# In the last expert pass, tiles with the rows of the first twelve token tiles run first, and their results are summed among the last tiles

**Profile.** The page is one execution under the profiler, slowest core; times in us unless marked ns, Lnnn a source line. Parts: engine busy times, 40 slices in busy tenths (PEclk is TensorE's granted clock), DMA queues, the critical chain, the costliest instruction groups (busy, mean ns, idle before and its releaser), DMA issues.

```text
span 1090.0 us, 22815 instructions
## 1 busy us (share of the span) xinstructions
PE 989.6 (91%) x7178; PEld 679.6 (62%) x7178; DVE 700.0 (64%) x1639; ACT 552.3 (51%) x1075; POOL 540.4 (50%) x704
## 2 busy tenths in 40 slices
PE   4889998879999899999999999999989999999930
PEld 2567876557788667665667765667656666666620
DVE  5779988969998555774435467545596333856336
ACT  3566766548888645433334564345643333333313
POOL 2434556765777665444443354443444444554315
PEclk9999999979999999999999999999999999999975
DMA  9900000000000144333337444356244335735352
GB/s 313 368 15 0 0 1 1 1 5 26 14 20 15 31 110 122 93 74 97 88 102 169 131 118 123 90 136 176 75 119 117 93 91 133 204 100 158 83 159 92
DMA packets 137352, 105.31 MB, mean 97 GB/s; under 512 B 84528, under 2 KB 124080, under 8 KB 137264
## 3 DMA queue, kind: packets, MB, share of 16 engines
q1 hardware_dynamic: 123632, 66.88, 23.3%
q0 software_dynamic: 13632, 37.24, 11.4%
HBM read 54.27 MB, written 31.20 MB: 78 GB/s over the span
## 4 chain that ended last, share of the span: by engine, by line
PE 69%; DVE 19%; issue 5%; POOL 3%; ACT 2%; DMA 1%; DVEq 1%; SPq 0%; ACTq 0%; POOLq 0%
PE psum_s L848 31%; PE psum_o L2085 16%; PE psum_s L2074 5%; PE psum_s L1588 4%; DVE arena L1367 3%; PE psum_t L1583 2%; PE psum_o L1628 2%; PE psum_o L1623 2%; PE psum_t L694 2%; DVE arena L1362 1%; PE psum_s L1565 1%; DVE arena L1347 1%; PE psum_t L2049 1%; DVE arena L1889 1%; DVE arena L833 1%
## 5 line engine op out<-in xcount | busy, mean ns | idle before, releaser
L848 PE MATMUL psum_s<-w_all,arena 128*128 x1704 | 391.9, 379 | 2.2 <-issue 1.4
L1775 POOL DMA_INDIRECT token_rows<-arena,result_row_of_row x142 | 145.3, 1023 | 314.3 <-ACT arena L1854 311.6
L848 PEld LDWEIGHTS psum_s<-w_all,arena 128*128 128x128 f16 x1704 | 158.2, 98 | 181.3 <-issue 6.6
L2085 PE MATMUL psum_o<-w_all,arena 128*128 x1704 | 209.3, 273 | 10.3 <-DVE arena L2014 9.3
L833 DVE SCALAR_TENSOR_TENSOR arena<-psum_s,gate_scale,arena 128x512 f32<-128x512 f32 x142 | 106.5, 750 | 160.2 <-PE psum_s L848 75.9
L2085 PEld LDWEIGHTS psum_o<-w_all,arena 128*128 128x128 f16 x1704 | 164.7, 98 | 54.4 <-issue 15.5
L2014 DVE TENSOR_TENSOR arena<-psum_s,arena 128x512 f16<-128x512 f32 x142 | 97.9, 690 | 130.7 <-ACT arena L1847 108.7
L1854 ACT ACTIVATE arena<-psum_o 128x256 f32<-128x256 f32 x142 | 54.5, 384 | 230.8 <-PE psum_o L2085 227.0
L809 POOL DMA_INDIRECT arena<-sorted_rows,token_of_row x142 | 143.1, 1008 | 53.0 <-issue 42.6
L827 ACT ACTIVATE arena<-psum_s,silu_scale 128x512 f32<-128x512 f32 x142 | 97.6, 687 | 106.9 <-issue 54.1
L1847 ACT ACTIVATE arena<-psum_s 128x512 f16<-128x512 f32 x142 | 84.8, 597 | 29.5 <-PE psum_s L2074 22.5
(11 more groups left out here) (281 smaller groups left out, 1308.1 us busy)
## 6 DMA issues: line engine op xcount, KB each, us to landing
w_all<-in_L_ffn_w SPq DMA_DIRECT2D x24, 512.0 KB, 10.0
arena<-token_rows SPq DMA_DIRECT2D x48, 256.0 KB
sorted_rows<-w_all SPq DMA_DIRECT2D x24, 256.0 KB
out<-x_sb SPq DMA_DIRECT2D x8, 512.0 KB, 3.0
arena<-token_rows SPq DMA_DIRECT2D x8, 512.0 KB, 7.3
arena<-sorted_rows,token_of_row POOLq DMA_INDIRECT x142
arena<-arena SPq DMA_TRANSPOSE x142
token_rows<-arena,result_row_of_row POOLq DMA_INDIRECT x142
```

What stands on the lines that cost most here:

```text
L848: last = nc.tensor.matmul(bank, e_xT[:, u, lx * DC + c, :], w_split[:, bass.ds(e * EW + at, FF)], start=(q == 0), stop=(q == 3 * DC - 1))
L1775: nc.gpsimd.indirect_dma_start(rows, bass.IndirectOffsetOnAxis(ap=targets[:, at : at + 1], axis=0), y_row[:, u, :], None).then_inc(s_sent[ ...
L2085: last = nc.tensor.matmul(psum_e, hT[:, lh, c, :], w_split[:, bass.ds(e * EW + at, D)], start=(q == 0), stop=(q == 3 * FC - 1))
```

**Old kernel.**

| | before |
|---|---|
| median of three runs | 1092.34 us |
| the profiled execution's own time | 1091.75 us |
| its span in the profile | 1090.0 us |
| TensorE matmul busy | 989.6 us (91%) |
| VectorE busy | 700.0 us (64%) |
| ScalarE busy | 552.3 us (51%) |
| GpSimd busy | 540.4 us (50%) |
| last matmul of the last tile (L2085) begins | 1045.70 us |
| final loads are issued | 1050.31 us |
| last add (L2038) begins | 1083.66 us |

**Reference program.**

```python
x = x + layernorm(attn(layernorm(x)))          # attention, one head of 128
z = layernorm(x)
for _ in range(2):                             # LOOPS
    z_norm = rmsnorm(z, norm_w)
    scores = softmax(z_norm @ router_w)        # 8 experts
    vals, idx = top_k(scores, 2)
    vals = vals / (sum(vals) + 1e-9)
    mixed = sum over the 2 picked experts of val * (silu(z_norm @ w1[e]) * (z_norm @ w3[e])) @ w2[e]
    z = z + mixed
x = x + layernorm(z)
```

**Modification.** The last pass still runs the leftover rows first. Each expert's rows of the second sequence are now split in two: rows of token tiles 0 to 11 (together with the leftovers, rounded up to whole tiles) go into tiles that run first, the rest into tiles behind them. From the counts a bound follows: after tile 38 of the pass all rows of the first twelve token tiles have been sent (`LOW_DONE` is 38 here). From step 40 on SyncE loads the results of one pair of token tiles a step, and from step 42 on VectorE sums a pair a step and takes its statistics, now with `bn_aggr` in place of the nine small operations per group. Two more pairs are summed after the last step, and the last two pairs follow their loads after the last send. The routing of that pass gains the operations that place the two parts. GpSimd computes the roots per group and adds eight tiles; VectorE adds the last eight. The stores are three of four tiles and two of two. Four hunks that only resize `start_i`, `start_f` and reuse them are left out.

```diff
@@ -411,6 +412,9 @@
         order = [(l, h) for l in range(LOOPS) for h in range(B)]
         END = len(order) - 1
+        LOW = 12
+        LOW_DONE = (NT * 2 * P - FULL * P + 2 * P * LOW + NE * (P - 1)) // P
+        assert LOW_DONE + 2 < MIXED
...
@@ -544,8 +548,35 @@
             link(nc.vector.tensor_tensor(tmp, start, rest_rows, ALU.subtract))
             link(nc.vector.tensor_tensor(step, tmp, rest_start, ALU.subtract))
+        def rest_and_low_tiles_first(dve, link, r):
+
+            R = routing[r > 0]
+            rows = [R.start_f[:, q, :] for q in range(14)]
+            total, low, start, own, step, shift, all_rows, low_rows, end, start_high, own_low, step_low, low_beyond, end_low = rows
+            rest, rest_rows, rest_start, rest_end = (carried[:, q, :] for q in range(4))
+            counted = tok_exp(R.sum)
+            nc.vector.tensor_tensor(own, rest_rows, rest, ALU.subtract)
+            nc.vector.tensor_tensor(shift, rest_start, rest, ALU.add)
+            nc.vector.tensor_tensor(total, counted[:, NT - 1, :], rest, ALU.add)
+            link(nc.vector.tensor_tensor(low, counted[:, LOW - 1, :], rest, ALU.add))
+            link(nc.vector.tensor_scalar(R.start_i, R.start_f[:, 0:2, :].rearrange("p k e -> p (k e)"), float(P - 1), None, ALU.add))
+            link(nc.vector.tensor_scalar(R.start_i, R.start_i, -P, None, ALU.bitwise_and))
+            link(nc.vector.tensor_copy(R.start_f[:, 6:8, :].rearrange("p k e -> p (k e)"), R.start_i))
+            nc.vector.tensor_tensor(total, all_rows, low_rows, ALU.subtract)
+            nc.vector.tensor_tensor(own_low, low_rows, rest, ALU.subtract)
+            link(nc.vector.tensor_tensor(low, low_rows, rest_rows, ALU.subtract))
+            nc.vector.tensor_tensor_scan(end, total, zero_tile[:, 0:NE], 0.0, ALU.add, ALU.add)
+            link(nc.vector.tensor_tensor_scan(end_low, low, zero_tile[:, 0:NE], 0.0, ALU.add, ALU.add))
+            nc.vector.scalar_tensor_tensor(start, end_low, rest_end[:, NE - 1 : NE], low, ALU.add, ALU.subtract)
+            link(nc.vector.scalar_tensor_tensor(end, end, rest_end[:, NE - 1 : NE], total, ALU.add, ALU.subtract))
+            nc.vector.tensor_scalar(start_high, end, end_low[:, NE - 1 : NE], None, ALU.add)
+            link(nc.vector.tensor_tensor(low_beyond, start, rest_rows, ALU.subtract))
+            nc.vector.tensor_tensor(step, low_beyond, rest_start, ALU.subtract)
+            link(nc.vector.tensor_tensor(step_low, start_high, low_rows, ALU.subtract))
+            link(nc.vector.tensor_tensor(step_low, step_low, low_beyond, ALU.subtract))
+
         def expert_starts(dve, link, r):
-            (rest_tiles_first if r % B else full_tiles_first)(dve, link, r)
+            (rest_and_low_tiles_first if r == END else rest_tiles_first if r % B else full_tiles_first)(dve, link, r)
         def expert_rows_of_tiles(dve, link, r):
             R = routing[r > 0]
...
@@ -554,9 +585,16 @@
             beyond = tok_exp(R.both[:, C : 2 * C])
             link(nc.vector.tensor_tensor(R.sum, R.sum, R.both[:, C : 2 * C], ALU.subtract))
             link(nc.vector.tensor_tensor(R.sum, R.sum, R.both[:, 0:C], ALU.add))
+            if r == END:
+                own_low, step_low = (per_expert(R.start_f[:, q, :]) for q in (10, 11))
+                nc.vector.tensor_tensor(tok_exp(R.tmp), tok_exp(R.sum), own_low, ALU.is_ge)
             link(nc.vector.tensor_tensor(beyond, tok_exp(R.sum), own, ALU.is_ge))
+            if r == END:
+                nc.vector.tensor_tensor(tok_exp(R.tmp), tok_exp(R.tmp), step_low, ALU.mult)
             nc.vector.tensor_tensor(tok_exp(R.both[:, 0:C]), tok_exp(R.sum), shift, ALU.add)
             link(nc.vector.tensor_tensor(beyond, beyond, step, ALU.mult))
+            if r == END:
+                link(nc.vector.tensor_tensor(R.both[:, C : 2 * C], R.both[:, C : 2 * C], R.tmp, ALU.add))
             link(nc.vector.tensor_tensor(R.sum, R.both[:, 0:C], R.both[:, C : 2 * C], ALU.add))
         def rows_of_tokens(dve, link, r):
...
@@ -651,6 +689,12 @@
                                                  threshold.unsqueeze(1).to_broadcast(shape), ALU.is_ge))
                     link(nc.vector.tensor_reduce(R.expert[:, q, :], cmp, AX.X, ALU.add))
                 of = expert_of[:, FULL:COLUMNS]
+                if r == END:
+                    high = R.start_f[:, 9, :]
+                    link(nc.vector.tensor_tensor(R.expert[:, 0, :], R.expert[:, 0, :], R.expert[:, 1, :], ALU.add))
+                    link(nc.vector.tensor_tensor(cmp, tile_row.unsqueeze(2).to_broadcast(shape),
+                                                 high.unsqueeze(1).to_broadcast(shape), ALU.is_ge))
+                    link(nc.vector.tensor_reduce(R.expert[:, 1, :], cmp, AX.X, ALU.add))
                 link(nc.vector.scalar_tensor_tensor(of, R.expert[:, 0, :], -1.0, R.expert[:, 1, :], ALU.add, ALU.add))
                 nc.vector.tensor_scalar(of, of, NE - 1, None, ALU.bitwise_and).then_inc(s_eid, 1)
...
@@ -730,8 +774,14 @@
         z_early.append(take((NT - 2) * D))
         hot_p = results.bitcast(F16)
         halves = results.rearrange("p (s g k d) -> p s g k d", s=2, g=2, k=2)
-        last_results = [w[:, 0 : 2 * slots * D].rearrange("p (g k d) -> p g k d", g=slots, k=2)
-                        for w in (results, z_early[1], arena[:, tab_at:], arena)]
+        last_words = (results[:, 0:1024], results[:, 1024:2048], arena[:, 0:1024], arena[:, 1024:2048],
+                      z_early[1][:, 0:1024], z_early[1][:, 1024:2048], arena[:, 2048:3072], z_early[1][:, 2048:3072])
+        last_results = [w.rearrange("p (g k d) -> p g k d", g=2, k=2) for w in last_words]
+        LAST = ((0, 4), (4, 8), (8, 12), (12, 14), (14, NT))
+        LAST_LOAD, LAST_SUM = LOW_DONE + 2, LOW_DONE + 4
+        SUMMED = 2 * (MIXED - LAST_SUM)
+        assert 3072 <= routing_words and SUMMED == 8 and LOW == 12
+        last_mv = rms[:, :, :].rearrange("p h t -> p (h t)").rearrange("p (t k) -> p t k", k=2)
         f_shift = f_tmp[:, 3, :]
         row_split = w_all[:, NE * NG * GROUP :].bitcast(F16).rearrange("p (s v l d) -> p s v l d", s=2, v=2, l=2)
...
@@ -1732,9 +1787,24 @@
                 sp.wait_ge(s_out_r, t + slots)
                 sp.dma_start(out_view[:, t : t + slots, :], x_rows[:, t : t + slots, :]).then_inc(s_out, 16)
+            def load_last(p):
+
+                for c in range(2):
+                    at = (2 * order[END][1] + c) * S + 2 * p * P
+                    sp.dma_start(last_results[p][:, :, c, :],
+                                 token_rows[at : at + 2 * P, :].rearrange("(g p) d -> p g d", p=P)).then_inc(s_tok[p], 16)
+
             for k, plan in enumerate(plans):
                 for t in range(PASS[k]):
                     turn_rows(sp, FIRST[k] + t + 2)
+                    if k == END and t == LAST_LOAD:
+                        for u in range(UNROLL):
+                            sp.wait_ge(s_sent[u], landed(u, FIRST[k] + LOW_DONE))
+                        sp.wait_ge(s_z, (B + END) * NT)
+                        sp.wait_ge(s_out_r, NT)
+                        load_last(0)
+                    if k == END and 0 <= t - LAST_LOAD < LOW // 2 - 1:
+                        load_last(t - LAST_LOAD + 1)
                     if k and t == plan.load:
                         for u in range(UNROLL):
                             sp.wait_ge(s_sent[u], landed(u, FIRST[k] + (CARRY if k % B else 0)))
...
@@ -1749,16 +1819,15 @@
             for u in range(UNROLL):
                 sp.wait_ge(s_sent[u], landed(u, ALL))
-            sp.wait_ge(s_z, (B + END) * NT)
-            sp.wait_ge(s_out_r, NT)
-            for q in range(QUADS):
-                for c in range(2):
-                    at = (2 * order[END][1] + c) * S + q * slots * P
-                    sp.dma_start(last_results[q][:, :, c, :],
-                                 token_rows[at : at + slots * P, :].rearrange("(g p) d -> p g d", p=P)).then_inc(s_tok[q], 16)
-            for c in range(QUADS, B * QUADS):
-                store_out(c)
-            sp.wait_ge(s_out, 16 * B * QUADS)
+            for p in range(LOW // 2, PAIRS):
+                load_last(p)
+            for q, (a, b) in enumerate(LAST):
+                if q < 2:
+                    sp.wait_ge(s_out_r, NT + b)
+                else:
+                    sp.wait_ge(s_last_out, b - LAST[2][0])
+                sp.dma_start(out_view[:, NT + a : NT + b, :], x_rows[:, NT + a : NT + b, :]).then_inc(s_out, 16)
+            sp.wait_ge(s_out, 16 * (QUADS + len(LAST)))
         @block.gpsimd
         def _(pool):
...
@@ -1775,6 +1844,24 @@
                 nc.gpsimd.indirect_dma_start(
                     rows, bass.IndirectOffsetOnAxis(ap=targets[:, at : at + 1], axis=0),
                     y_row[:, u, :], None).then_inc(s_sent[u], 16)
+
+            def last_root(q):
+
+                a, b = LAST[q]
+                pool.wait_ge(s_last_mv, b)
```

(93 more changed lines are left out.)

**Forecast.** It took a serial tail after the last sent rows landed, 28.7 us from first sum to last add, as the bound. Tail gain, step delays and routing, -19.7 + 2 + 2.7, gave -15 to -17.5 us: 1075.5 us, range 1070 to 1081.

**After the run.** The kernel now needs 1.7% less time.

The kernel with the change took 1074.24 us (median of 4 runs, 1073.85 to 1075.98) against 1092.79 us before (4 runs beside it, 1092.13 to 1093.46): a ratio of 0.9833, 95% interval 0.9816 to 0.985. Measured once more on another occasion it took 1077.04 us against 1093.33 us: 0.9859, 0.984 to 0.9877.

What follows compares the result with a forecast made beforehand.

Steps and rivals of the forecast that it cites:

- The tail: After the last sent rows land: 11 us in place of 28.7, plus 2 us from loads and store; gain about 19.7 us.
- loads and store: At the kernel's end: smaller final loads and a store of two tiles instead of four save another 2 us.
- The last two pairs: In the tail: only pairs 6 and 7 wait for the final loads and take 5.8 us.
- the stretch from the last root to the last add: At the end of the tail, after the two pairs: 3.7 us.
- the 1.5 us that I allowed for its queue: In the tail: perhaps 1.5 us more because GpSimd has adds queued ahead of its roots.
- Sums inside the steps: Steps 42 to 45 of the last pass: 2.9 us per pair, about 0.5 us delay per step, 2 us in all.
- Routing: Pass before the last, VectorE without idle time: an extra comparison and reduction, 0.54 us each, and small operations, together about 2.7 us.
- The sum: Whole kernel: -19.7 + 2 + 2.7, or -15 to -17.5 us, giving 1075.5 us; faster by over 0.2% with chance 0.95.
- The feared way out: Late loop loads, each of four sums holding up TensorE some 7 us: about 1103 us; slower by over 0.2%, chance 0.03.

**Why the prediction was right, and where its steps missed.**

The main cause of the gain is that the results of twelve token tiles are loaded and summed before the last rows have landed: in the changed kernel the sums of these six pairs ended at 1053.11 us, and the last loads could be issued at 1053.96, when the last sent rows had landed. The stretch from the last gate operation (VectorE's L833 before, L888 after, once per tile) to the end of the span, called the tail here, fell from 47.51 to 27.08 us. The new placement of rows alone, with the old tail, left this stretch at 47.48 us and the kernel at 1096.71 us; the new tail alone, with the old placement, brought it to 43.45 us and the kernel to 1088.71 us. With early loads but all sums behind the last step it was 34.81 us. Taken in this order, 4.1 of the 20.4 us come from the leaner tail, 8.6 from loading six pairs early and summing them while the last sends and loads run, and 7.7 from summing four of them inside steps, with the first root moved ahead of the last send. What stays is the wait for the last rows: the sums of the last two pairs begin 12.20 us after the last gate operation, where the first final sum before began 13.21 us after it.

**The tail.** I forecast 19.7 us less: 11 us in place of 28.7 from the first final sum to the last add, and 2 us in loads and store. Measured were 10.55 us (1057.52 to 1068.07) and, from the last gate on, 20.43 us in all. The size held, but two of its terms were off and offset each other. The last two pairs took 6.55 us and not 5.8, because the last pair's sums ran beside GpSimd's adds (3.19 us in place of 1.67); the stretch from the last root to the last add took 2.60 us and not 3.7. The 1.40 us between them, in which GpSimd finished the root ahead, stand against the 1.5 us that I allowed for its queue, and loads and store gave 2.28 us where I had said 2. With GpSimd's eight adds moved to VectorE the tail was 25.63 us, 1.57 us less than in a run of the change beside it.

**Sums inside the steps.** I charged 0.5 us to each of four steps, 2 us in all. This term was wrong. The three steps with sums ahead of the last tile took 4.35 to 4.37 us and those without 4.36 to 4.38, since VectorE's 2.46 us of sums and statistics (I had estimated 2.9) only used up time it had free: its delayed subtraction still ended 0.37 us before TensorE began the products that read it. The cost came once, at the last tile, where no further tile's products hide the delay: its subtraction began 3.12 us after the gate operation in place of 2.38, which is 0.74 us and is contained in the tail.

**Routing.** I forecast 2.7 us. The three routing steps took 20.77 us in place of 17.73, 3.04 us more, and 20.75 to 20.81 us in every kernel with the new placement. I had no term for TensorE's clock: in the first trace of the change, after 3.18 us without work (1.75 before), the next twelve products took 2.74 us in place of 1.48 at a granted clock of 0.51, and this step cost 1.51 us more. About 1.3 us of that go with the slow products, as the step took 6.28 us with them and 5.00 us in a kernel whose extra products filled the gap. In a second run of the change the slow products fell into the step ahead, under VectorE's work: the routing steps took 20.81 us there and the step behind them 4.99, so they cost next to nothing. The remaining 0.2 us over the 4.77 us of before are there without slow products in that step too; their cause stays open. So does that of a further 0.7 us at the start of the last pass, which showed in both runs of the change and with the new placement alone, but not in four others, three of them with the same routing and early loads.

**The sum.** I had -15 to -17.5 us and 1075.5 us, and 1074.24 us was measured, 18.55 us less than before and inside 1070 to 1081. My terms add up to -15.0 us, which is 1077.3 us; no term stood behind the other 1.8 us or behind the 17.5. The 2 us that I charged for the steps did not arise, and the 1.5 us behind the routing, which I had left out, came in their place. The closeness is partly luck: the part behind the first gate operation shrank by 14.98 us in that trace, and 2.62 us came from an early start of the expert passes, in code that the change does not touch. In the second run of the change the start was ordinary, the part behind it shrank by 16.38 us, and the median was 1077.04 us against 1093.33.

**The feared way out.** Slower would have been loads that come late, so that each of the four sums holds up TensorE by some 7 us. This did not occur: loads were issued at 1024.78 and 1029.14 us and the first sum ran at 1032.91 without a wait.

**What to carry to other kernels.**

When the end of a kernel waits for a scatter to land, ask which results could be complete earlier, and order the work so that a fixed bound says when; the gain lies behind the last product, and the price is what the ordering itself costs upstream (here 3 us of routing and 0.2 to 1.7 us in the step behind it against 20.4 us). Here extra work beside a pipelined step was free because the engine's idle time in that step covered it, and it showed up only in the last step, which had nothing to hide it. For a difference of a few microseconds, cut both traces at the same instructions and compare stage by stage: stages that the change doesn't touch tell how much of the total is chance.

**What the runs showed of the hardware.**

GpSimd's adds slow VectorE's sums. In the kernel with all sums at the end, four `scalar_tensor_tensor` of 128x256 took a median of 0.94 us each (939 to 1003 ns) beside GpSimd's adds and 0.48 us elsewhere; GpSimd's own four adds took 3.3 us beside the sums and 2.76 us where VectorE was idle (the groups at 1059.59 and at 1054.51 us of the changed kernel). The four sums and the four adds began together and were done in 3.60 us, less than the 4.40 us that 1.64 for the sums and 2.76 for the adds would make one behind the other, so part of the work still overlapped. With the adds taken from GpSimd the last pair's sums in the changed kernel's tail went from 3.19 to 1.67 us. The Trainium skill, "GPSIMD Engine Reference", section 1 Specifications, gives GpSimd's SBUF interfaces as shared with VectorE, with contention for VectorE instructions with two SBUF inputs. The sums have two such inputs, and the traces agree.

TensorE's granted clock fell around gaps of 2.0 to 3.2 us in the routing. The granted clock there (columns: us, busy time of each engine, granted clock, DMA share, GB/s), before:

```profile
812.90:815.00 2.10, 2.05 (x18) 1.78 (x19) 2.10 (x9) 0.48 (x2) 0.00 (x0) 1.00 0.88 240
```

and after:

```profile
813.50:816.70 3.20, 3.16 (x16) 2.48 (x17) 3.20 (x13) 0.38 (x1) 0.00 (x0) 0.51 0.45 123
```

The 0.51 is the lower of the two levels, 1.2 GHz in place of 2.4. In all five traces with the longer routing and no extra products, twelve products around it ran slow, in one step or the next (2.74 to 3.97 us, with 1.48 or 2.76 us at full clock); the two traces with the old routing, whose longest gaps there are 1.75 and 1.77 us, show none. With eleven products put into the longest gap, one trace shows none either, though it kept a gap of 2.05 us; how much of that is chance stays open. The Trainium skill, "TensorE: Matmul & The Clock Gate", part 1, describes a default that is throttled and activity that releases it. The trace agrees: from 816.80 us on, behind the slow products, the next twelve took 2.75 us, as they do at full clock.

The clock also varies between executions of the same code. Between 50 and 55 us, in a stage that is the same in both kernels, before had

```profile
50.00:55.00 5.00, 4.45 (x12) 1.46 (x12) 1.68 (x3) 0.00 (x0) 0.00 (x0) 0.66 1.10 348
```

and after

```profile
50.00:55.00 5.00, 2.76 (x12) 1.09 (x12) 2.97 (x3) 0.34 (x1) 0.00 (x0) 1.00 1.10 349
```

The same twelve products took 4.45 and 2.76 us, behind gaps of 1.42 and 1.41 us; what made the difference is not shown. Over the eight traces the expert passes began between 374.68 and 379.71 us.
